# Graph attention and mixture of experts: small weights on ScalarE's DMA queue in even pieces, x read first, statistics and roots reordered

**Trace summary.** One profiled execution on the slowest core, in us unless ns is written; L12 is line 12 of the kernel. 1 busy time (PEld: TensorE's weight loads), 2 busy tenths in 40 slices (PEclk: granted clock), 3 DMA queues, 4 the chain that ended last, 5 costly groups with the idle time before them and its releaser, 6 DMA issues.

```text
span 419.1 us, 9299 instructions
## 1 busy us (share of the span) xinstructions
PE 335.3 (80%) x2196; PEld 293.6 (70%) x2197; DVE 263.7 (63%) x1099; ACT 277.2 (66%) x885; POOL 167.5 (40%) x241
## 2 busy tenths in 40 slices
PE   0732999999999999999962149989899999999600
PEld 0621777877778878787842049988899999999500
DVE  0589854558686888879568888565444444444145
ACT  1261943697989697878575526868788888988500
POOL 4000000000000181817277736888666665677600
PEclk9985899999896989698985558999999999999955
DMA  3999979999999999993921131233222222221189
GB/s 84 366 425 423 409 267 415 425 418 421 424 421 418 393 412 420 389 399 113 413 91 51 45 75 55 78 91 97 81 81 66 76 63 76 64 78 58 47 289 312
DMA packets 35212, 97.76 MB, mean 233 GB/s; under 512 B 5890, under 2 KB 20352, under 8 KB 26848
## 3 DMA queue, kind: packets, MB, share of 16 engines
q1 hardware_dynamic: 30720, 87.87, 54.9%
q0 software_dynamic: 4448, 9.39, 6.3%
HBM read 85.23 MB, written 12.01 MB: 232 GB/s over the span
## 4 chain that ended last, share of the span: by engine, by line
PE 70%; DVE 12%; DMA 8%; SPq 3%; issue 3%; ACT 2%; DVEq 0%; POOL 0%; POOLq 0%
PE ps L596 24%; PE ps L708 15%; PE ps L698 15%; PE ps L608 4%; DMA raw<-in_adjT 3%; PE ps L619 3%; PE ps L618 3%; DMA x<-in_x_rows 3%; PE ps L563 2%; PE ps L642 2%; PE ps L687 2%; DMA yplane<-planes 1%; DVE mask L1034 1%; PE ps L634 1%; DVE x L1639 1%
## 5 line engine op out<-in xcount | busy, mean ns | idle before, releaser
L596 PE MATMUL ps<-mask,g 128*128 128x512 f32 x448 | 116.2, 420 | 0.5 <-ACT mask L896 0.5
L596 PEld LDWEIGHTS ps<-mask,g 128*128 128x128 f32 x448 | 90.1, 204 | 20.8 <-ACT mask L896 0.8
L493 POOL TENSOR_TENSOR still<-nhalf 128x1 f32<-128x1 f32 x79 | 18.9, 239 | 197.2 <-DVE slot L1374 168.8
L932 ACT ACTIVATE hT<-ps,w1c 128x128 f32<-128x128 f32 x284 | 81.0, 368 | 12.9 <-PE ps L698 11.4
L698 PE MATMUL ps<-xsT,w1c 128*128 128x128 f32 x568 | 76.7, 279 | 4.7 <-issue 4.7
L508 POOL DMA_INDIRECT disp<-xrow,slot x64 | 71.7, 1120 | 18.3 <-issue 18.0
L708 PE MATMUL ps<-w,hT 128*128 x568 | 75.3, 276 | 0.2 <-issue 0.2
L515 POOL DMA_INDIRECT planes<-ys,yid x71 | 70.4, 992 | 12.3 <-issue 11.9
L1034 DVE TENSOR_SCALAR mask<-raw 128x2048 fp32r<-128x2048 int32 x57 | 69.1, 1221 | 9.6 <-PE ps L596 5.8
L698 PEld LDWEIGHTS ps<-xsT,w1c 128*128 128x128 f32 x568 | 70.2, 194 | 5.7 <-issue 5.6
L708 PEld LDWEIGHTS ps<-w,hT 128*128 128x128 f32 x568 | 68.9, 192 | 0.6 <-issue 0.4
(11 more groups left out here) (235 smaller groups left out, 492.6 us busy)
## 6 DMA issues: line engine op xcount, KB each, us to landing
raw<-in_adjT SPq DMA_DIRECT2D x64, 1024.0 KB, 10.3
xs<-disp SPq DMA_DIRECT2D x71, 65.0 KB
yplane<-planes SPq DMA_DIRECT2D x16, 256.0 KB, 5.5
x<-in_x_rows SPq DMA_DIRECT2D x4, 512.0 KB, 9.0
xT<-in_xT SPq DMA_DIRECT2D x4, 512.0 KB, 9.4
w1b<-in_w SPq DMA_DIRECT2D x1, 2048.0 KB, 9.5
w<-in_w SPq DMA_DIRECT2D x1, 2048.0 KB, 13.4
out<-x SPq DMA_DIRECT2D x8, 256.0 KB, 5.7
```

Source lines behind the costliest of these rows:

```text
L596: m = mmul(ps[par][:], g[:, k, HALF * h + a, :], edges[:, a], start=(h == 0 and a == 0 and k == 0), stop=(h == 1 and a == HALF - 1 and k = ...
L932: m = act.activation(hT[:, j % 4, k * P:(k + 1) * P], ps[j % 2][:, k * P:(k + 1) * P], ACT.Gelu, bias=w1c[:, j % 4, H + k:H + k + 1])
```

**Starting point.**

| what | value |
|---|---|
| time, median of 3 runs | 418.9 us (418.26 to 420.06) |
| the profiled execution | 420.84 us, its span 419.1 us |
| TensorE busy (matmul) | 335.3 us, 80% |
| ScalarE busy | 277.2 us, 66% |
| VectorE busy | 263.7 us, 63% |
| GpSimd busy | 167.5 us, 40% |
| DMA | 97.76 MB, mean 233 GB/s |
| mean granted clock of TensorE | 0.88 |

**Reference program.**

```python
x = x + gnn(layernorm(x), adj, 1, W_gcn, W_att, a_att)
x = x + ffn(layernorm(x), Wg, bg, W1, b1, W2, b2)

def gnn(x, adj, k, W_gcn, W_att, a_att):
    logx = logmap0(x, c)                        # norm and arccosh of each row
    Wx = logx[:, 1:] @ W_gcn                    # 127 x 127
    tmp = concatenate([zeros((N, 1)), Wx], axis=1)
    h_in = logmap0(proj(expmap0(tmp, c), c), c) # norm of each row of Wx
    h = h_in @ W_att
    e = h @ a_att[:F] + (h @ a_att[F:]).T
    att = softmax(where(adj > 0, e, MASK_FILL), axis=1)
    emb = proj(elu(att @ h), c)
    return expmap0(sigmoid(logmap0(emb, c)), c)
```

**Modification.** The five small weights leave SyncE's queue for ScalarE's; the two that are stored in 127 rows are read in two transfers each (112 rows, 15 rows), so there are seven. x by rows is issued as four chunks ahead of x by columns. VectorE takes the first 8 statistics ahead of the first weight step, 4 behind it, 4 behind the second, and 16 behind the third. The copies of the logits (`take_logits`), on which the squares wait, come behind the vector steps. On ScalarE the requests for roots stand behind 4, 12 and 16 squares (before: 16, 24 and 32). The first masks move by one step.

```diff
+EVEN = DC // 16 * 16
-            sp.dma_start(waT[:], waT_in).then_inc(s_small, 16)
-            sp.dma_start(a2[:], a2_in).then_inc(s_small, 16)
-            sp.dma_start(wgT[0:DC, :], wgT_in).then_inc(s_small, 16)
-            sp.dma_start(waq[0:DC, 0:D], wa_in).then_inc(s_small, 16)
-            sp.dma_start(vraw[:, 0:DC], wg_in).then_inc(s_small, 16)
             for c in range(4):
                 sp.dma_start(x[:, CH * c:CH * c + CH, :], x_rows[:, CH * c:CH * c + CH, :]).then_inc(s_x[c], 16)
+            for c in range(4):
                 sp.dma_start(xT[:, 1024 * c:1024 * (c + 1)], xT_in[:, 1024 * c:1024 * (c + 1)]).then_inc(s_xT[c], 16)
...
-            pe.wait_ge(s_small, 16 * 5)
+            pe.wait_ge(s_small, 16 * 7)
...
         def _(act):
+            act.dma_start(waT[:], waT_in).then_inc(s_small, 16)
+            act.dma_start(a2[:], a2_in).then_inc(s_small, 16)
+            for rows in (slice(0, EVEN), slice(EVEN, DC)):
+                act.dma_start(wgT[rows, :], wgT_in[rows, :]).then_inc(s_small, 16)
+                act.dma_start(waq[rows, 0:D], wa_in[rows, :]).then_inc(s_small, 16)
+            act.dma_start(vraw[:, 0:DC], wg_in).then_inc(s_small, 16)
             act.preload_act_table_set("natural_log_exp_and_others")
...
-            square_features(0, 16)
+            square_features(0, 4)
             functions(st, s_va, 1, s_av, *root(vec[:, 3:5, :], vec[:, 0:2, :]))
-            square_features(16, 24)
+            square_features(4, 12)
             functions(st, s_va, 2, s_av, *root(vec[:, 7, :], vec[:, 6, :]))
-            square_features(24, NT)
+            square_features(12, 16)
             functions(st, s_va, 3, s_av, (vec[:, 8, :], vec[:, 8, :], ACT.Ln, {}))
+            square_features(16, NT)
...
+            def statistics(t0, t1):
+                v.wait_ge(s_x[t0 // CH], 16)
+                for t in range(t0, t1):
+                    st.did(v.bn_stats(bn[:, t, :], x[:, t, 1:D]))
+
+            statistics(0, CH)
             v.wait_ge(s_pw, 1)
             v.tensor_copy(waq[0:DC, D:G], ps[0][0:DC, 0:1]).then_inc(s_pwc, 1)
+            statistics(CH, CH + CH // 2)
             v.wait_ge(s_pw, 2)
...
+            statistics(CH + CH // 2, 2 * CH)
             v.wait_ge(s_pw, 3)
             v.tensor_copy(vc[:], ps[0][:, 0:256]).then_inc(s_pwc, 1)
-            for c in range(4):
-                v.wait_ge(s_x[c], 16)
-                for t in range(CH * c, CH * c + CH):
-                    st.did(v.bn_stats(bn[:, t, :], x[:, t, 1:D]))
-                    if t % CH == CH - 1 and c > 0:
-                        take_logits(2 * c - 2)
-                        take_logits(2 * c - 1)
+            statistics(2 * CH, 3 * CH)
+            statistics(3 * CH, NT)
             st.settle()
...
             st.step(TT(vec[:, 11, :], vec[:, 17, :], x[:, :, 0], ALU.subtract))
-            take_logits(6)
-            take_logits(7)
+            take_logits(0)
+            take_logits(1)
             v.wait_ge(s_va, 1)
...
-            make_mask(0, 0, True)
+            for i in range(2, 4):
+                take_logits(i)
             v.wait_ge(s_va, 2)
...
             st.did(v.reciprocal(vec[:, 26, :], vec[:, 4, :]))
-            make_mask(0, 1, True)
+            for i in range(4, 8):
+                take_logits(i)
+            make_mask(0, 0, True)
             st.settle()
             v.wait_ge(s_av, 3)
             st.step(TT(vec[:, 15, :], vec[:, 8, :], vec[:, 26, :], ALU.mult))
+            make_mask(0, 1, True)
             v.wait_ge(s_fca, NT)
```

More of the change, by code:

```diff
@@ L1010, in _ @@
             TS(center[:], ident[:], -1.0 / D, None, ALU.add).then_inc(s_cdve, 1)
[L1011 to L1020, removed]
             def take_logits(i):
@@ L1036, in _ @@
             EV, OD = D // 2, DC - D // 2
-            for c in range(4):
-                v.wait_ge(s_x[c], 16)
-                for t in range(CH * c, CH * c + CH):
+            def statistics(t0, t1):
+                v.wait_ge(s_x[t0 // CH], 16)
+                for t in range(t0, t1):
                     st.did(v.bn_stats(bn[:, t, :], x[:, t, 1:D]))
-                    if t % CH == CH - 1 and c > 0:
-                        take_logits(2 * c - 2)
-                        take_logits(2 * c - 1)
+            statistics(0, CH)
+            v.wait_ge(s_pw, 1)
+            v.tensor_copy(waq[0:DC, D:G], ps[0][0:DC, 0:1]).then_inc(s_pwc, 1)
+            statistics(CH, CH + CH // 2)
+            v.wait_ge(s_pw, 2)
+            v.tensor_copy(vraw[:, DC:P], ps[0][:, D:G]).then_inc(s_cdve, 1)
+            v.tensor_copy(vraw[:, P:P + D], ps[0][:, 0:D]).then_inc(s_pwc, 1)
+            st.did(v.tensor_copy(wpost[:, D:G], ident[:, 0:1]))
+            v.wait_ge(s_pwc, 2)
+            st.did(v.tensor_copy(wpost[:, 0:D], vraw[:, P:P + D]))
+            statistics(CH + CH // 2, 2 * CH)
+            v.wait_ge(s_pw, 3)
+            v.tensor_copy(vc[:], ps[0][:, 0:256]).then_inc(s_pwc, 1)
+            statistics(2 * CH, 3 * CH)
+            statistics(3 * CH, NT)
             st.settle()
```

**Estimate beforehand.** The prediction took a serial chain from loads through VectorE statistics and ScalarE roots and squares as the bound. The step behind all squares would come at about 28.6 us instead of 32.03, so 418.9 - 3.4 = 415.5 us, range 413.0 to 418.5.

**Effect.** The edit cost 0.9% of the run time.

| | before | after |
|---|---|---|
| median time | 418.97 us (418.26 to 420.06, 4 runs) | 424.11 us (422.22 to 424.99, 4 runs) |
| ratio, 95% interval | 1 | 1.009 (1.0052 to 1.0129) |
| span of the traced execution | 419.1 us | 421.5 us |

The kernel became slower. The medians lie 5.1 us apart, a quotient of 1.012; what follows goes by the ratio of 1.009, which is a loss of 3.8 us, between 2.2 and 5.4 us. Forecast was 415.5 us.

What follows compares the result with a forecast made beforehand.

Steps and rivals of the forecast that it cites:

- the serial chain from the loads to alpha: First stage: loads, VectorE statistics, ScalarE roots and squares, then alpha; what the step at 32.03 us gains should reach the end.
- the head start of the adjacency transfers: Around the first attention halves: what these transfers gain beyond the squares' step should end in a longer pause, awaiting buffers.
- The arrival of the weights: Loads at the kernel's start: the weights were estimated in at about 9 us, beside x, against 11.42 us before.
- The product of the weights ready at 12.5 us: First stage, after the weights arrive: their product ready at 12.5 us, with sixteen of the 32 statistics behind it.
- the sum: Whole kernel: squares' step at about 28.6 us instead of 32.03, so 418.9 - 3.4 = 415.5 us.
- From the weights' product to the squares' end: First stage, 12.5 to about 28.6 us: statistics 3.16, squares 8.3, roots about 1.6, handing over 0.7 us, with vector steps.
- ScalarE then owes 8.3 us of squares: ScalarE after the first root request: 8.3 us of squares, as none starts earlier behind the logits' copies.
- The sixteen statistics in series: VectorE, behind the weights' product: half of the 32 statistics, costing 3.16 us.
- The first root is asked for at about 18 us: First stage, after statistics and vector steps: the first root request at about 18 us, 7 us earlier.
- The strongest way to the other side: Weights share engines with x, land at 14 us or later; squares' step about 34.3, kernel 421.2 us; slower over 0.5%: 0.07.

**Why the prediction was wrong.**

The prediction said 415.5 us, faster by 3.4; measured were 424.11 us, slower by 5.1 between the medians and by 0.9% in the ratio (1.009, 1.0052 to 1.0129), which is 3.8 us. The step behind all squares, by which the stage is followed here, is the vector step that waits until ScalarE has squared all 32 tiles of the product of x.

**The main cause.** The weights come in 4.5 us later than before, at 15.9 instead of 11.4 us, because on a queue of their own they share the DMA engines with what SyncE's queue moves, x first; and 24 of the 32 statistics, the vector steps and all squares stand behind them in program order, so that the x which is now early is not used. Both halves are shown. With SyncE's transfers held back until the weights were in, the last weight landed in 1.9 us instead of 11.7. With only the loads of the change, in the old order, the kernel was slower by 0.79% (0.58 to 0.99). With the weights still late but all statistics moved ahead of them, the step behind the squares came at 33.76 us instead of 37.04, and the kernel took the time of the one before (ratio 1.0003, 0.997 to 1.0037). Which transfer holds up the weights by how much is not shown: x by rows is in at 10.3 us, and from 10 to 14 us 151 of their 748 packets move beside x by columns and 0.46 MB of GpSimd's write, which no run took away by itself.

**What bounds the stage: right up to the product u, only in part behind it.** The prediction took the serial chain from the loads to alpha as the limit, with what the step behind all squares gains or loses going on to the end, and the head start of the adjacency transfers ending in a longer pause. That step moved by +5.0 us and the product u by +5.0, and the transfers did pause longer (busy shares around the first attention halves 0.76 and 0.75 after, 0.87 and 0.76 before). But the first attention half moved by +4.0 us, as u took 8.57 us instead of 9.56, and the time by 3.8 us (2.2 to 5.4). In two other runs less of the delay arrived as well: with x held the step was 2.5 us late and the time 1.0 us longer (-0.3 to 2.4), with all statistics first 1.7 and 0.1 us (-1.3 to 1.6). Where the rest is made up behind the first attention half is left open. That the medians' 5.1 us is so near to the step's 5.0 is therefore no proof of the chain.

**The arrival of the weights: the step that failed.** "I estimate the weights in at about 9 us, beside x": they were in at 15.9 us. "The product of the weights ready at 12.5 us": VectorE copied it at 19.25 us. The estimate named no row for this time, and what sharing the engines costs stood only in its way to the other side. In the first 16 us the weights' queue moved 0.26 MB in 748 packets beside 997 packets and 3.67 MB of SyncE's queue, and the weights were in only when most of x by rows and by columns was. The product's delay alone moves the sum by 6.75 us, from 28.6 to 35.4 us for the step behind the squares.

The Trainium skill, "DMA: Bandwidth & Descriptors", section "Queues, rings and completion order", says that a DMA engine takes turns between queues packet by packet. The packet counts fit that, where a division by bytes would have let 0.26 MB through early; turns of single engines are not visible in this trace, so that part is argued and not shown.

**From the weights' product to the squares' end: too short by 1.7 us.** Forecast were 16.1 us (12.5 to 28.6), measured 17.8 (19.25 to 37.04). The terms held (16 statistics 3.16 us, squares 8.3 us); most of the missing time is one wait of ScalarE, 1.52 us before the ninth square, since the next logits' copy stands behind a root's answer and the vector steps after it on VectorE. "ScalarE then owes 8.3 us of squares" in one run was too smooth.

**The sixteen statistics in series: priced rightly, behind a wrong start.** The prediction put them behind the weights' product at 3.16 us, and they took 3.16 us. "The first root is asked for at about 18 us" missed because that product came late: it was asked for at 24.98 us, about as before (25.37), and ran at 26.38 us. Moving all 24 statistics that stand behind a weight step was worth 3.3 us at the step behind the squares.

**The strongest way to the other side: the one that came about, at a higher price.** It said: weights at 14 us or later, statistics and squares in series behind them, the step at about 34.3 us, 421.2 us in all. Measured were 15.9, 37.04 and 424.11 us. Slower by over 0.5% had a chance of 7%.

**What is not a cause by itself.** Putting the weights back ahead of x did not help (ratio 1.008): the weights were in at 12.36 us, but now x was late, the eight statistics ahead of the first weight step made TensorE wait, and the product of the weights was copied at 17.94 us (before the change at 14.76). The change traded two arrivals for each other, and its order of work needs both early. How the loss divides between order and loads when both arrive as in the kernel before is left open: a run that should have told (the old order with the weights first, 1.0008) landed between its two expectations.

**What to carry to other kernels.**

A small transfer that a serial chain waits for is not freed by a queue of its own: beside megabytes on another queue, 63.5 KB took 11.7 us here, and 1.9 us when that queue was held. So price it by who shares the engines with it. Issued ahead on the same queue, or with the large ones held, the weights came earlier here (12.36 and 5.63 us), but x came later. When one input is made earlier, look in the program order at what stands between it and its first use; an early x is worth only the work that no longer queues behind the other, late input. Where two inputs feed a chain, put the work that needs only the first in front of the wait for the second, and check what this does when the arrival order turns round.

**What the hardware showed that was not expected.**

- The weights move very slowly in the kernel before: the DMA view of its first 16 us (40 slices of 0.4 us, busy tenths and GB/s) shows 22 GB/s for nine slices (3.6 to 7.2 us), with less than a tenth of the engines busy:

```profile
DMA  0000331000000000002999997999899899989999
GB/s 0 0 0 0 61 102 1 0 6 22 22 22 22 22 22 22 22 22 45 328 407 251 167 176 179 236 266 195 287 307 317 317 358 358 328 328 358 358 430 420
```

  In the same kernel other stretches moved 420 GB/s. With the two 127-row weights read as 112 and 15 rows on ScalarE's queue, and x held, all weights were in at 5.6 us instead of 11.4; the split by itself was not tried. The Trainium skill, "DMA: Bandwidth & Descriptors", section "Why a DMA increments its semaphore by 16 and not by 1", states that a transfer of 127 partitions from these queues runs on a single DMA engine; the stretch at 22 GB/s agrees.
- Weights this early bring nothing here: in the old order, with the product of the weights copied at 8.96 us instead of 14.76, the kernel still took the same time (ratio 1.0008).
- x issued 1.25 us earlier than in the kernel before, behind the split weights, arrived earlier only in its first chunk (statistics at 10.56 us): the second ended a wait of 4.08 us at 16.27 us, and the last was waited for until 22.15 us (before: 21.50). GpSimd's write of spare rows (0.47 MB) is under way from 10.5 to 14.5 us, and in the kernel before from 7.7 to 12 us. Whether it is what slows x was not tried.
